# One transfer each for x0 and w0, a later place for the squares' weights, and a shorter last warm-up product

### Which function is being tuned?

```python
x0 = h = inputs                                # (1024, 32, 64), float32
for i in range(2):
    z = jnp.einsum('bhd,bmd->bhmd', h, x0).reshape(batch, H * M, dim)
    out = jax.nn.relu(jnp.einsum('bcd,oc->bod', z, Ws[i]) + bs[i][None, :, None])
    if i == 0:
        h = out[:, :64, :]
        finals.append(out[:, 64:, :])
    else:
        finals.append(out)
return jnp.sum(jnp.concatenate(finals, axis=1), axis=-1)
```

### Which lines change?

x0's two copies come by one transfer that reads the 32 fields twice. w0 comes by one transfer of 4 KB per partition in place of three of 1, 2 and 1 KB, and GpSimd's three additions all wait for it. The transfer of the squares' weights is issued behind the two that bring chunk 1's rows. Of the three warm-up products the last has 256 columns in place of 512.

```diff
-WARM_UP = 3
+WARM_UP = [512, 512, 256]
...
-            for half in range(2):
-                sp.dma_start(x0[32 * half:32 * half + 32], fields[0]).then_inc(x0_loaded, 16)
-            for k, some in enumerate(W0_PIECES):
-                sp.dma_start(staged_w0[:, some], w0[:, some]).then_inc(w0_loaded[k], 16)
-            sp.dma_start(w0f[:, 4], w0_squares).then_inc(w0_squares_loaded, 16)
+            sp.dma_start(x0, bass.AP(fields.tensor, 0, [[0, 2], [N, 32], [1, N]])).then_inc(x0_loaded, 16)
+            sp.dma_start(staged_w0, w0).then_inc(w0_loaded, 16)
             sp.dma_start(qa[:, 1, 0:3], rows[1, :, 0:3]).then_inc(rows1_half_loaded, 16)
             sp.dma_start(qa[:, 1, 3:5], rows[1, :, 3:5]).then_inc(fields_loaded[1], 16)
+            sp.dma_start(w0f[:, 4], w0_squares).then_inc(w0_squares_loaded, 16)
...
-                act.wait_ge(x0_loaded, 2 * 16)
+                act.wait_ge(x0_loaded, 16)
...
-            for k, some in enumerate(W0_PIECES):
-                pool.wait_ge(w0_loaded[k], 16)
+            for some in W0_PIECES:
+                pool.wait_ge(w0_loaded, 16)
                 nc.gpsimd.tensor_tensor(w0f[:, some], staged_w0[:, some, 0], staged_w0[:, some, 1], ALU.add).then_inc(w0f_ready, 1)
...
-            for _ in range(WARM_UP):
-                nc.tensor.matmul(out1[:], r1[:, 0:P], r1[:], start=True, stop=True)
+            for n in WARM_UP:
+                nc.tensor.matmul(out1[:, 0:n], r1[:, 0:P], r1[:, 0:n], start=True, stop=True)
```

More of the change, by code:

```diff
@@ L139, in build @@
         hpicks_ready = sem("hpicks_ready")
-        w0_loaded = [sem(f"w0_loaded{k}") for k in range(3)]
+        w0_loaded = sem("w0_loaded")
         a0_picked = sem("a0_picked")
```

### What did one profiled run look like?

How to read it: one execution, slowest core, us unless ns; L and a number is a source line. 1 busy time by engine, 2 the same in 40 slices (tenths; PEclk the granted TensorE clock), 3 DMA queues, 4 the chain that set the end, 5 groups by cost and what they waited for, 6 DMA issues and landing times.

```text
span 265.6 us, 2911 instructions; the slowest of 8 cores (264.7 to 265.6 us)
## 1 busy us (share of the span) xinstructions
PE 257.4 (97%) x913; PEld 170.3 (64%) x913; DVE 237.7 (89%) x210; ACT 228.4 (86%) x472; POOL 224.8 (85%) x84
## 2 busy tenths in 40 slices
PE   7799999999999999999999999999999999999994
PEld 2344655565666765777667776777677676776663
DVE  2469999969999999989999999999999997999771
ACT  2577837898999999999999999999999898997751
POOL 3137944749889899999999999999999999999892
PEclk9999999999999999999999999999999999999999
DMA  2899704277847567482837567482737051330000
GB/s 67 283 275 370 244 27 98 62 164 221 160 169 164 192 129 226 93 212 86 170 156 167 188 142 214 104 235 75 176 127 157 2 119 39 87 78 0 1 0 10
DMA packets 12032, 36.48 MB, mean 137 GB/s; under 512 B 1456, under 2 KB 2096, under 8 KB 10224
## 3 DMA queue, kind: packets, MB, share of 16 engines
q1 hardware_dynamic: 11840, 36.21, 51.0%
q0 software_dynamic: 96, 0.00, 0.2%
q10 hardware_dynamic: 80, 0.07, 0.1%
HBM read 21.51 MB, written 0.10 MB: 81 GB/s over the span
## 4 chain that ended last, share of the span: by engine, by line
ACT 34%; DVE 32%; POOL 13%; issue 9%; PE 7%; DMA 3%; SPq 0%; ACTq 0%; DVEq 0%
DVE z L469 18%; POOL zl L437 12%; ACT zh L275 11%; ACT out L296 9%; ACT tail_h L286 4%; ACT p_ps L308 3%; DMA p_sb<-w 3%; DVE p_ps L475 2%; DVE zl L480 2%; ACT zh L278 2%; DVE tail_l L485 2%; DVE tail_h L484 2%; PE out L622 2%; PE out L610 2%; ACT h L290 2%
## 5 line engine op out<-in xcount | busy, mean ns | idle before, releaser
L437 POOL TENSOR_TENSOR zl<-z,zh 128x1536 fp32r<-128x1536 f32 (+2 forms) x69 | 214.3, 3140 | 21.0 <-ACT zh L275 20.9
L469 DVE TENSOR_TENSOR z<-p_ps,qa 128x1536 f32<-128x1536 f32 (+1 forms) x64 | 128.0, 2013 | 0.1
L275 ACT ACTIVATE zh<-z 128x1536 fp32r<-128x1536 f32 (+2 forms) x69 | 91.1, 1328 | 7.2 <-DVE z L469 6.5
L616 PE MATMUL out<-zh,w1h 128*128 128x512 f32 x204 | 82.2, 403 | 0.1
L617 PE MATMUL out<-zh,w1l 128*128 128x512 f32 x204 | 79.8, 391 | 0.0
L622 PE MATMUL out<-zl,w1h 128*128 128x512 f32 x204 | 67.5, 444 | 1.8 <-POOL zl L437 1.6
L622 PEld LDWEIGHTS out<-zl,w1h 128*128 128x128 f32 x204 | 37.4, 188 | 25.0 <-POOL zl L437 9.8
L610 PE MATMUL out<-z,w1f 128*128 128x512 f32 x104 | 50.4, 592 | 0.0
L616 PEld LDWEIGHTS out<-zh,w1h 128*128 128x128 f32 x204 | 38.3, 188 | 11.2 <-issue 2.3
L617 PEld LDWEIGHTS out<-zh,w1l 128*128 128x128 f32 x204 | 38.3, 188 | 9.4 <-issue 1.2
L296 ACT ACTIVATE out<-out,b_sb 64x64 f32<-64x64 f32 x120 | 33.0, 275 | 0.4
(11 more groups left out here) (74 smaller groups left out, 198.4 us busy)
## 6 DMA issues: line engine op xcount, KB each, us to landing
qa<-rows SPq DMA_DIRECT2D x14, 1280.0 KB, 9.8
p_sb<-h SPq DMA_DIRECT2D x56, 256.0 KB, 4.2
w1f<-w SPq DMA_DIRECT2D x4, 256.0 KB, 10.6
qa<-rows SPq DMA_DIRECT2D x1, 768.0 KB, 9.3
qa<-rows SPq DMA_DIRECT2D x1, 512.0 KB, 10.4
p_sb<-w SPq DMA_DIRECT2D x2, 128.0 KB, 5.6
p_sb<-w SPq DMA_DIRECT2D x1, 256.0 KB, 7.8
p_sb<-fields SPq DMA_DIRECT2D x2, 64.0 KB, 2.1
```

Source lines behind the costliest of these rows:

```text
L275: nc.scalar.activation(zh[:, slot(item), some], z[:, slot(item), some], ACT.Copy).then_inc(zh_ready, 1)
L437: nc.gpsimd.tensor_tensor(zl[:, slot(item), some], z[:, slot(item), some], zh[:, slot(item), some].bitcast(F32), ALU.subtract).then_inc(zl ...
L469: nc.vector.tensor_tensor(z[:, slot(item), 0:n], p.unsqueeze(1).to_broadcast([P, n, N]), q[:, 0:n], ALU.mult).then_inc(z_ready, 1)
L616: nc.tensor.matmul(out, wh[j], zh[:, slot(item), j], start=opens and j == 0, stop=False)
```

### How fast was the old version?

| | |
|---|---|
| timed runs | 268.17 and 286.97 us |
| profiled execution, its own time | 267.44 us |
| span of its slowest core | 265.6 us (cores 264.7 to 265.6) |
| granted TensorE clock | 0.997 to 1.000 |
| busy share of the span | PE 97%, DVE 89%, ACT 86%, POOL 85% |
| the chain that ended last | ACT 34%, DVE 32%, POOL 13%, issue 9%, PE 7%, DMA 3% |

### What did the forecast say?

The prediction took the kernel's start as bound by one transfer, w0's middle piece landing at about 10.0 us. First-layer passes ending 2 us earlier, less 0.2 us for contention, gave 1.8 us off 267.7: 265.9 us, range 264.0 to 268.6.

### Faster or slower?

New time over old: 1.0154, so slower.

The changed kernel takes 272.24 us (median of 11 runs, 271.31 to 273.49) where the kernel before takes 267.98: a ratio of 1.0154, with a 95% interval from 1.0120 to 1.0188. It is 4 us slower, and the time lies above the range of 264.0 to 268.6 us.

A forecast was written before the change was run, and what follows sets the result against it.

The forecast's parts named there:

- Picks and head products come 0.85 us earlier: Kernel start, TensorE: with the last warm-up product's two passes halved, picks and head products come 0.85 us earlier, the last at about 9.7 us.
- Eight passes of 0.43 us: Chunk 0's first layer on TensorE: eight passes of 0.43 us, begun at 8.1 us, end at about 11.6 us.
- w0 should land by 6 to 8 us: Kernel start: w0, sent as one transfer, lands by 6 to 8 us; its middle piece had landed at about 10.0 us.
- the gaps in the stream before: Transfers from 3 to 8 us: bursts with gaps of nothing between them, read as the price of starting each of several transfers.
- 2 us earlier: End of TensorE's layer-0 products on chunk 0: about 11.6 us in place of 13.65 us, 2 us earlier.
- The 0.2 us that the prediction took off for contention: Whole time: 0.2 us taken off the gain for what contention gives back, leaving 1.8 us of 267.7.
- The squares' weights … should be there by then: Squares' weights, now behind chunk 1's rows: there by about 11.6 us, when layer 0's passes end, if the whole stream moves up.
- A head start there should reach the end of the span: ScalarE's and VectorE's chunk 0 work after layer 0: VectorE hardly pauses from 18 us, so an earlier start reaches the end.

### Why was the prediction wrong?

The main cause of the loss is x0's one transfer. Its access pattern has the two copies outermost, and it was carried by 2 of the 16 DMA engines: with the 32 fields outermost instead, the same bytes came with 14 more of the small packets that close a transfer, one for each engine, the semaphore behind it was raised 16 times and not twice, and x0's copy started at 3.7 to 4.3 us and not at 6.4 to 9.0. Put into the kernel before by itself, this one transfer gave 271.60 us against 267.63, a ratio of 1.0138 (1.0105 to 1.0172), where the whole change gave 1.0154 (1.0120 to 1.0188). It delays every core: the earliest then began to round chunk 0's h, the result of its first layer, at 16.5 us, where the latest before did at 14.8. It is not the only loss. With the whole change but x0's transfer, six of eight cores rounded h at 13.5 to 14.9 us and two at 16.6 and 17.0.

Point by point:

- **"Picks and head products come 0.85 us earlier."** The failed step. The picks can't begin without x0's lows, the remainders of its rounding. The prediction took them as ready at 4.78 us, as in the kernel before, and priced the new form of the transfer at nothing. On the slowest core the lows were ready at 10.29 us, and the picks began at 10.44 us where they had begun at 6.88. The shorter warm-up saved nothing, as TensorE then waited for x0 for 5.07 us. With x0 in two transfers again the picks did begin earlier, at 5.68 us in the mean of eight cores against 6.42 before: the term was near its size, but stood behind a wait that the sum left out.
- **"Eight passes of 0.43 us."** They took 0.85 us where the clock had fallen. On the slowest core the granted clock was 0.50, the 1.2 GHz level, from 8 to 18 us, after TensorE had had nothing to do from 5.36 to 10.44 us, and the passes took 6.33 us. The prediction had no term for this. With a long warm-up that kept TensorE at work while x0 was late, the passes took 3.67 us on 13 of 16 cores, and the median core rounded chunk 0's h at 16.4 and 16.6 us on two chips, against 17.9 for the change and 14.4 before. So the clock makes some 1.3 to 1.5 us of the median core's 3.45 us, and the late data the rest: an estimate, as it compares different chips, and the long warm-up itself held up the picks on 11 of the 16 cores.
- **"w0 should land by 6 to 8 us."** Half right. With x0 in two transfers it was whole at 7.1 to 8.9 us, where the middle piece had landed at 9.2 to 10.0 us before. In the changed kernel it came at 8.6 to 11.6. That x0's slow packets held w0's share up on the engines they ran on would fit, but was not tried by itself. Nor was it tried whether the gaps in the stream before were the price of starting several transfers, as the prediction read them.
- **"2 us earlier."** Even with x0 in two transfers again this fails, for the core with the longest wait between its picks and w0 sets the time. With the whole change but x0's transfer, the best core of the profile ended at 264.4 us, ahead of the 264.7 to 265.6 of before. The slowest, at 267.7 us, had finished its picks at 6.92 us, waited 2.24 us for w0, and ran its passes in 6.65 us at the lower clock. That kernel's four runs took 269.55 to 293.75 us against 267.63 before, the two lowest 0.7 and 0.9% above. These two alone would not give the ratio on record, 1.0147 (1.0057 to 1.0238), so the size of this loss stays poorly bounded. Before, the first piece of w0 fed two passes into the wait on six of eight cores; in one piece, w0 leaves TensorE with nothing. Two more products of zeros in the wait kept all eight cores at 3.6 to 3.7 us. The 0.2 us that the prediction took off for contention is separated by no run.
- **"The squares' weights … should be there by then."** Missed. With x0 in two transfers four of eight cores waited for them by 0.38 to 1.45 us, with the wait filled up to 1.68. In the changed kernel this does not show, as everything else is later still.
- **"A head start there should reach the end of the span."** Right, and the delay reaches it as well: from the rounding of chunk 0's h to the end it is 250.7 to 250.9 us on all 32 cores of four profiles.

The two losses don't add up. Where x0 is late, w0 mostly arrives in the meantime: on six of eight cores of the changed kernel the passes follow the picks without a pause. What stays open is what w0's one transfer would bring to the whole time with x0 in two transfers, the full warm-up and the squares' weights in their old place. The starts of the rounding of chunk 0's h, 12.76 to 16.07 us there, held both gains and losses.

### What carries over to other kernels?

Merging transfers is not free of shape: before two transfers become one, look at which dimension stands outermost, and put the long one there, not the copies, or leave the two transfers as they are. At the start of a kernel, where one wait follows the other, price what TensorE does while it waits: here late data that cost some 2 us cost an estimated 1.3 us or more again in clock, and behind a wait of 2.24 us the passes took 3 us longer. Small pieces that come early are worth keeping for the work that they put into the gap. With eight cores one core's long wait sets the time, so read all cores, not the typical one.

### What was not expected of the hardware?

x0's 64 packets of 2 KB ran with 1.5 to 2.0 under way in the mean, from 2.5 to 6.4 us on core 7, where before, in two transfers of 32 rows, they were through from 1.8 to 3.0 us on core 1 with up to 19 at once. The Trainium skill states this rule on the page "DMA: Bandwidth & Descriptors", in the section "Rules for kernel authors": an outermost dimension below 16, a leading broadcast of copies for instance, confines the transfer to at most that many engines. The trace agrees: 14 closing packets fewer than with 32 outermost, which is 16 less 2. What the packets' own pace leaves unexplained is core 7's last wait: its packets were through at 6.4 us, one of the two engines reported its share at 6.77 us and the other only at 8.92, and the copy began at 8.95. Why is open.

How long TensorE idles does not by itself settle whether its clock falls. With the whole change but x0's transfer, two cores paused for 1.05 and 1.19 us ahead of the passes, and these took 5.40 us; with the last warm-up product back at 512 columns, one core paused for 2.39 us, on another chip, and its passes took 3.70.

The granted clock in the records does not always tell the pace. In the changed kernel's profile core 0 is listed at 1.000, yet its weight loads for the first layer start 0.85 us apart and then 0.43:

```profile
12.45 0.34 PEld L579 LDWEIGHTS out<-z,w0f 128*128 128x128 f32 x1 [0.52 <-issue]
...
13.30 0.34 PEld L579 LDWEIGHTS out<-z,w0f 128*128 128x128 f32 x1 [0.52 <-issue]
14.16 0.25 PEld L579 LDWEIGHTS out<-z,w0f 128*128 128x128 f32 x1 [0.52 <-issue]
14.65 0.19 PEld L579 LDWEIGHTS out<-z,w0f 128*128 128x128 f32 x1 [0.24 <-issue]
15.08 0.19 PEld L579 LDWEIGHTS out<-z,w0f 128*128 128x128 f32 x1 [0.24 <-issue]
```

The Trainium skill warns on the page "TensorE: Matmul & The Clock Gate", section "Seeing it yourself", that the clock's trace events have been seen to be unreliable. This core agrees: it is the spacing of the weight loads that shows at which level the passes ran.
